# Co-attention's features computed tile by tile inside its loop, and the overflow experts' loads spread over several turns of SyncE's queue

## The chip, the cores and the metric

The kernel runs on one core of one Trainium2 chip. The metric is device time in microseconds, the median of three executions. In this text a core has five engines with a queue each: TensorE (PE: matmuls, transposes), VectorE (DVE), ScalarE (ACT), GpSimd (POOL) and SyncE (SP), which here only issues DMAs. Each engine works its own queue strictly in order and waits on semaphores where the code says so.

## The reference, cut to what matters

The model is a four-stage network on 1024 tokens of 128 features: cross attention over 6404 context rows with 16 heads, a feed-forward stage with 31 routed experts and a shared one, a co-attention with the same context, and a feed-forward stage with 32 routed experts (one per token) and a shared one. The change touches the third stage and the fourth. The third, with `hc` the 1024 normalised tokens ("queries" below) and `hq` the 6404 context rows:

```python
Sim = (hc @ w1)[:, :, None] + (hq @ w2)[:, None, :] + einsum('bid,bjd->bij', hc * w3, hq) + b_sim[0]
A = softmax(Sim, axis=2)
hq_hat = einsum('bij,bjd->bid', A, hq)
Batt = softmax(max(Sim, axis=2), axis=1)
hc_bar = einsum('bi,bid->bd', Batt, hc)[:, None, :]
feats = concatenate([hc, hq_hat, hc * hq_hat, hc * broadcast(hc_bar)], axis=-1)
x = x + (feats @ W_qv + b_qv)
```

The fourth normalises `x`, takes for each token the largest of 32 logits `x @ gate_w`, scales the token by the sigmoid of it, sends it through that expert (`silu(g) * u @ down`) and adds the shared expert:

```python
topk_val = max(logits); scores = sigmoid(topk_val)[:, None]; xs = x * scores
order = argsort(topk_ids); sorted_x = xs[order]
d = grouped_mm(silu(g) * u, routed_down_w, tokens_per_expert)
return shared_out + d[argsort(order)]
```

## The kernel before, in words

All 1024 tokens stay in SBUF as 8 tiles of 128 (`TT = 8`). In the co-attention each tile `q` is a turn of `co_tile(q, more)`, written once for every engine. The context is cut into 13 chunks of 512 keys (`STEPS = 13`, the last one has 260). Per chunk `c` PE computes the scores of the next tile (`similar(q + 1, c)`, L877), transposes the exponentials of this one (`turn_probs`, L885) and multiplies the chunk before by the context (`weigh_context`, L896, which adds up in PSUM bank 4). ACT takes the exponential (L1191) and copies the next tile's scores out (L1179). DVE copies the transposed exponentials out of PSUM (L1456) and takes a maximum over the next tile's scores (L1436). At the end of a tile DVE adds up the denominators, inverts (L1464, L1466) and writes the tile's `hq_hat` into `res` (L1471, semaphore `hq_ready`). The last tile (`more` false) has no next tile, so its steps lack `similar`, the score copy and the maximum.

What stands behind the last tile is one chain, on all 8 tiles at once: DVE and POOL form the softmax over the queries (L1482 to L1489, two all-reduces on POOL, one exponential on ACT, L1202), PE forms `hc_bar` (L925), DVE folds it into the first block of `W_qv` (L1493, `wf_ready`), PE transposes `res` (L606), ACT copies it to `turned` (L1042), DVE multiplies by `xnT` (L1496), PE makes 24 matmuls in three blocks of weights (L934 to L936), DVE adds them to `x_nat` (L1498), `layernorm(x_nat)` follows (L1257 to L1267, with a square root on ACT, L1049), PE transposes `xn` and forms the 32 logits per token (L944), and DVE takes the maximum and its place (L1508 to L1517: `gates`). A second DVE chain (L1526 to L1555) then gives every token its slot, POOL scatters the tokens to `xs_sorted` in DRAM (L589), and PE works the shared expert meanwhile (L952 to L960).

The routed experts follow as 39 tiles of 128 sorted tokens (`tiles1`): 32, one for each expert, and 7 (`extra1`) overflow tiles, whose expert is read from `tile_expert` at run time (L311). Per tile PE does a transpose (L986), four matmuls (L1002) two tiles behind and two (L1011) four tiles behind. SP loads the sorted tokens in 10 groups `g` of 4 tiles (`load_tokens(g)`, L486; `XS_GROUP = 4`) into 8 slots and stores finished outputs in groups of 4 (`store_outputs`, L491). In turn `g == 4`, between the token load and the store, it loads the seven overflow experts (three DMAs of 128 KB each, L459 to L461) into slots that the first seven tiles have left. POOL gathers the outputs at the end (L596), DVE adds them (L1596), and SP writes `out`.

## Time and profile before

| what | us |
|---|---|
| median of 3 executions | 1811.47 (1809.13 to 1811.84) |
| the profiled execution's own time | 1811.99 |
| its span in the profile | 1810.2 |
| PE busy / DVE / ACT / POOL | 1693.2 / 1285.2 / 1128.6 / 65.5 |
| co-attention, one turn of `co_tile` (start of L877 at 1584.93 to the next tile's at 1613.49) | 28.56 |
| end of the last tile's matmuls to `gates` done | 1660.6 to 1694.85 |
| first to last of the 39 expert tiles on PE | 1719.66 to 1792.26 |

Of each row in the trace below the first number is the start in microseconds from the span's start, the second the duration; "x8" means that eight instructions of the kind are merged into one row. A 128x128 float32 matmul is two instructions in the trace, a transpose is one. The bracket at a row's end tells how long the engine had been idle and what ended that. The granted clock (PEclk) is 1.00 at 2.4 GHz and 0.50 at 1.2 GHz.

### The profile page before, as it was taken

To read this page: it belongs to the slowest core of one execution; us is meant where nothing else is said; L and a number is where in the kernel's file an instruction comes from. 1 tells how busy PE (TensorE), PEld (TensorE's weight loads), DVE (VectorE), ACT (ScalarE), POOL (GpSimd) and SP (SyncE) were. 2 spreads that over 40 slices of the span, in tenths; PEclk is the share of its full clock that TensorE was granted. 3 is DMA by queue.
4 is the path that set the end of the run, shared out by engine and by line. 5 is a ranking of instruction groups with operands and counts; after the bars stand their busy time and mean duration, and the time that the engine had idled before them with its cause. 6 is when DMAs were issued, how large, how long until landed. Compare 5 with 4: busy or idle time off the path is not lost.

```text
span 1810.2 us, 27143 instructions
## 1 busy us (share of the span) xinstructions
PE 1693.2 (94%) x9704; PEld 713.8 (39%) x9705; DVE 1285.2 (71%) x1754; ACT 1128.6 (62%) x2271; POOL 65.5 (4%) x267
## 2 busy tenths in 40 slices
PE   4799999999999999999999999999699899998575
PEld 2422222222222222222222222422577577777475
DVE  5978888888888888888888888772366656664522
ACT  3467777777777777777777777678233455554132
POOL 1000000000000000000000000000000000000101
PEclk8899999999999999999999999999599899998788
DMA  3141120210201202102022020003011500004042
GB/s 110 29 44 16 15 25 5 28 21 9 25 13 20 25 4 27 18 13 25 8 24 25 5 26 6 3 1 130 15 39 39 152 1 1 1 1 140 24 114 73
DMA packets 65576, 58.83 MB, mean 32 GB/s; under 512 B 13209, under 2 KB 61801, under 8 KB 63833
## 3 DMA queue, kind: packets, MB, share of 16 engines
q1 hardware_dynamic: 63779, 55.67, 15.8%
q8 instruction: 77, 1.26, 0.3%
q0 software_dynamic: 512, 1.05, 0.2%
q10 hardware_dynamic: 1152, 0.39, 0.2%
q14 instruction: 56, 0.46, 0.1%
HBM read 31.22 MB, written 6.30 MB: 21 GB/s over the span
## 4 chain that ended last, share of the span: by engine, by line
PE 84%; issue 6%; DVE 4%; ACT 2%; DMA 1%; POOL 1%; SPq 0%; POOLq 0%; ACTq 0%; DVEq 0%
PE ps L736 23%; PE ps L729 21%; PE ps L655 19%; PE ps L896 5%; PE ps L877 5%; PE ps L839 3%; PE ps L816 3%; PE ps L885 2%; ACT probs L1124 1%; DVE step_max L1321 1%; PE ps L671 1%; PE ps L606 1%; POOL xs_sorted L589 0%; PE ps L758 0%; DVE xn L1267 0%
## 5 line engine op out<-in xcount | busy, mean ns | idle before, releaser
L1321 DVE TENSOR_REDUCE step_max<-ps 128x2 f32<-128x1024 f32 (+1 forms) x832 | 963.2, 1200 | 212.9 <-PE ps L655 212.8
L1124 ACT ACTIVATE probs<-ps 128x512 f32<-128x512 f32 x1632 | 842.4, 606 | 285.0 <-PE ps L729 284.9
L655 PE MATMUL ps<-kbufs,qbufs 75*128 75x512 bf16 (+1 forms) x1664 | 493.1, 378 | 17.0 <-DVE step_max L1321 10.6
L729 PE MATMUL ps<-qbufs,kbufs 78*128 78x512 bf16 x1632 | 499.8, 383 | 3.3 <-ACT probs L1124 1.4
L736 PE MATMUL ps<-probs,v 128*9 128x512 f32 x3264 | 436.1, 596 | 0.0
L729 PEld LDWEIGHTS ps<-qbufs,kbufs 78*128 78x128 bf16 x1632 | 124.1, 97 | 534.2 <-ACT probs L1124 424.8
L655 PEld LDWEIGHTS ps<-kbufs,qbufs 75*128 75x128 bf16 x1664 | 162.0, 98 | 175.2 <-issue 18.4
L1456 DVE COPY probs<-ps 128x512 f32<-128x512 f32 (+1 forms) x104 | 69.8, 671 | 85.1 <-PE ps L885 85.1
L736 PEld LDWEIGHTS ps<-probs,v 128*9 128x9 f32 x3264 | 49.5, 88 | 168.5 <-ACT probs L1124 143.6
L1179 ACT COPY k_parts<-ps 128x512 f32<-128x512 f32 (+1 forms) x104 | 59.1, 569 | 82.9 <-PE ps L877 82.7
L896 PE MATMUL ps<-kbufs,probs 128*128 128x128 f32 (+1 forms) x816 | 109.0, 277 | 0.1
L877 PE MATMUL ps<-c_T,ew 128*128 128x512 f32 (+1 forms) x208 | 104.0, 592 | 0.6 <-ACT k_parts L1179 0.6
L1410 DVE SCALAR_TENSOR_TENSOR res<-ps,gcol,res 128x128 f32<-128x128 f32 x256 | 72.0, 344 | 43.1 <-PE ps L839 21.3
L896 PEld LDWEIGHTS ps<-kbufs,probs 128*128 128x128 f32 (+1 forms) x816 | 99.8, 192 | 1.5 <-DVE probs L1456 0.3
L1164 ACT ACTIVATE probs<-ps,b1s 128x512 f32<-128x512 f32 x64 | 44.0, 687 | 73.7 <-PE ps L816 73.7
L1191 ACT ACTIVATE probs<-k_parts,nmax 128x512 f32<-128x512 f32 (+1 forms) x104 | 73.6, 707 | 14.4 <-DVE nmax L1441 9.4
L839 PEld LDWEIGHTS ps<-kbufs,probs 128*128 128x128 f32 x512 | 68.8, 196 | 32.7 <-issue 32.6
L1436 DVE TENSOR_REDUCE chunk_max<-k_parts 128x1 f32<-128x512 f32 (+1 forms) x104 | 68.1, 656 | 7.5 <-ACT k_parts L1179 7.5
L839 PE MATMUL ps<-kbufs,probs 128*128 128x128 f32 x512 | 69.3, 280 | 0.7 <-ACT probs L1164 0.7
L885 PEld LDWEIGHTS ps<-ident,probs 128*128 128x128 f32 (+1 forms) x408 | 49.6, 140 | 50.0 <-ACT probs L1191 26.3
L816 PE MATMUL ps<-xnT,kbufs 128*128 128x512 f32 x128 | 68.8, 620 | 0.0
L885 PE MATMUL ps<-ident,probs 128*128 128x128 f32 (+1 forms) x408 | 62.1, 274 | 2.4 <-ACT probs L1191 1.5
(251 smaller groups left out, 768.1 us busy)
## 6 DMA issues: line engine op xcount, KB each, us to landing
kbufs<-k_parts SPq DMA_DIRECT2D x45, 306.0 KB
kbufs<-in_L_ffn_We_dram SPq DMA_DIRECT2D x62, 64.0 KB, 1.9
xs_sorted<-zeros SPq DMA_DIRECT2D x1, 2496.0 KB, 17.2
kbufs<-in_ctx_dram SPq DMA_DIRECT2D x2, 1152.0 KB
qbufs<-q_parts SPq DMA_DIRECT2D x96, 24.0 KB
k_parts<-xs_sorted SPq DMA_DIRECT2D x9, 256.0 KB, 3.1
kbufs<-in_ctx_dram SPq DMA_DIRECT2D x2, 1024.0 KB, 10.0
v<-L_ffn_routed_gate_w_dram SPq DMA_DIRECT2D x16, 128.0 KB, 2.5
```

The source lines that it names most:

```text
L655: last = pe.matmul(ps[:, 3 + t, 0:w], qbuf[n % 3][0:ROW_SHIFT, t * P:(t + 1) * P], kbuf[h % 3][0:ROW_SHIFT, s * BANK:s * BANK + w], start= ...
L729: pe.matmul(ps[:, bank_of(place), :], kbuf[(n // 2) % 3][0:ROWS, t * P:(t + 1) * P], qbuf[n % 3][0:ROWS, :], start=True, stop=True).then_i ...
L736: pe.matmul(ps[j * STRIP:j * STRIP + DV, 7, :], v9[:, t, n // 2, :], probs[:, (KT * n + t) % SLOTS, :], start=(t < 4), stop=(t >= KT - 4), ...
L816: pe.matmul(ps[:, half, :], w1s[:, slot, :], xnT[:, half * HALF:(half + 1) * HALF], start=True, stop=True)\
L839: last = pe.matmul(ps[:, 2 + half, t * P:(t + 1) * P], hid[half][:, t * P:(t + 1) * P], w2s[:, slot, :], start=True, stop=True)
L877: pe.matmul(ps[:, c % 2, 0:width(c)], ew[:, :], c_T[:, c * BANK:c * BANK + width(c)], start=True, stop=True)\
L885: last = pe.transpose(ps[0:w, 2 + c % 2, k * P:(k + 1) * P], probs[:, c % 2, k * P:k * P + w], ident[:, :])
L896: last = pe.matmul(ps[:, 4, 0:P], probs[0:w, 2 + c % 2, k * P:(k + 1) * P], c_nat[0:w, 4 * c + k, :], start=(c == 0 and k == 0), stop=(c = ...
L1124: act.activation(probs[:, u % SLOTS, :], ps[:, bank_of(place), :], ACT.Exp, scale=SCALE)\
L1191: act.activation(probs[:, c % 2, 0:w], sims[:, c * BANK:c * BANK + w], ACT.Exp, bias=nmax1[:, 0:1], accum_out=dens[:, c:c + 1]).then_inc(S ...
L1321: dve.tensor_reduce(step_max[:, n % 2, 2 * pair:2 * pair + 2, s], ps[:, 3 + 2 * pair:5 + 2 * pair, 0:w], AX.X, ALU.max)\
L1410: last = dve.scalar_tensor_tensor(out=res[:, tt, :], in0=ps[:, 2 + half, t * P:(t + 1) * P], scalar=gcol[:, k, tt:tt + 1], in1=res[:, tt, ...
```

## The change

In the co-attention every engine's `co_tile(q)` also does the features of tile `q - 1`: PE transposes its `hq_hat` at chunk 3 (`turn_co`) and multiplies by the second and third block of `W_qv` at chunk 6 (`features`); DVE copies and multiplies after chunk 4 (`multiply_co`) and adds to `x_nat` after chunk 7 (`add_features`). In the last tile the softmax over the queries is done between the chunks (`attend_queries` on DVE, the exponential on ACT at chunk 4, `attended` on PE at chunk 8), and PE makes the eight matmuls of the first block at chunk 11 (`own_features`). DVE adds all those after chunk 12 and takes the statistics of tiles 0 to 6 before it writes the last tile's `hq_hat`. Behind the loop stand the last tile's features, a normalisation in two parts (0 to 6, then 7), and the logits, their maxima and `gates` in two halves of four tiles. In SP's loop over groups the seven overflow experts are loaded two by two in turns `g` = 3, 4, 5 and one in 6.

```diff
@@ SP
-                if g == 4:
+                if g == 3:
                     sp.wait_ge(S["experts_ready"], 1)
-                    for i in range(extra1):
+                for i in range(2 * (g - 3), min(2 * (g - 2), extra1)):
+                    if i >= 0:
                         sp.wait_ge(S["down_done"], i + 1)
                         load_expert(slots_early[i], of_tile(i), extra_loaded[i])
                 store_outputs((g - 2) * XS_GROUP, (g - 1) * XS_GROUP)
@@ PE
+            def turn_co(q):
+                pe.wait_ge(S["hq_ready"], q + 2)
+                if q >= 4:
+                    pe.wait_ge(S["hqt_copied"], q - 3)
+                pe.transpose(ps[:, 6, q % 4 * P:(q % 4 + 1) * P], res[:, q, :], ident[:, :]).then_inc(S["hqt_ready"], 1)
+
+            def features(q):
+                cut = slice(q * P, (q + 1) * P)
+                pe.wait_ge(S["prod_ready"], q + 1)
+                if q >= 4:
+                    pe.wait_ge(S["ft_added"], q - 3)
+                dst = ps[:, 7, q % 4 * P:(q % 4 + 1) * P]
+                pe.matmul(dst, turned[:, cut], w_feat[:, 1, :], start=True, stop=False)
+                pe.matmul(dst, acc_sb[:, cut], w_feat[:, 2, :], start=False, stop=True).then_inc(S["ft_ready"], 1)
+
+            def own_features():
+                pe.wait_ge(S["wf_ready"], 1)
+                pe.wait_ge(S["sim_copied"], STEPS * TT + 2)
...
                     if c:
                         weigh_context(q, c - 1)
+                    if q and c == 3:
+                        turn_co(q - 1)
+                    if q and c == 6:
+                        features(q - 1)
+                    if not more and c == 8:
+                        attended()
+                    if not more and c == 11:
+                        own_features()
                 weigh_context(q, STEPS - 1)
...
+            turn_co(TT - 1)
+            features(TT - 1)
@@ DVE
+            def multiply_co(q):
+                cut = slice(q * P, (q + 1) * P)
+                dve.wait_ge(S["hqt_ready"], q + 1)
+                dve.tensor_copy(turned[:, cut], ps[:, 6, q % 4 * P:(q % 4 + 1) * P]).then_inc(S["hqt_copied"], 1)
+                dve.wait_ge(S["hqt_copied"], q + 1)
+                dve.tensor_tensor(acc_sb[:, cut], xnT[:, cut], turned[:, cut], ALU.mult).then_inc(S["prod_ready"], 1)
+
+            def add_features(q):
+                dve.wait_ge(S["ft_ready"], q + 1)
+                link(dve.tensor_tensor(x_nat[:, q, :], ps[:, 7, q % 4 * P:(q % 4 + 1) * P], x_nat[:, q, :], ALU.add))
+                dve.sem_inc(S["ft_added"], 1)
...
                     if more:
                         chunk_maximum(q + 1, c)
+                    if q and c == 4:
+                        multiply_co(q - 1)
+                    if q and c == 7:
+                        add_features(q - 1)
+                    if not more:
+                        attend_queries(c)
...
                 if more:
                     row_maximum(q + 1)
+                else:
+                    spread_of(x_nat, 0, TT - 1)
...
-            layernorm(x_nat)
+            variances(0, TT - 1)
+            multiply_co(TT - 1)
+            deviate(x_nat, 0, TT - 1, 0, 4)
+            add_features(TT - 1)
+            spread_of(x_nat, TT - 1, TT)
+            variances(TT - 1, TT)
+            for t in range(4, TT - 1):
+                dve.tensor_scalar(xn[:, t, :], x_nat[:, t, :], mean_var[:, t, 0:1], rstd[:, 1, t:t + 1], ALU.subtract, ALU.mult)
+            deviate(x_nat, TT - 1, TT, TT - 1, TT)
```

PE's queue at the end of the last tile, before: the context products (L896), then `hc_bar` (L925), all transposes of `res` (L606) and the 24 feature matmuls, of which the first three stand here.

```order
L896 MATMUL ps<-kbufs,probs 128x128 x4
L885 MATMUL ps<-ident,probs 128x128 x2
L885 MATMUL ps<-ident,probs 4x128
L896 MATMUL ps<-kbufs,probs 128x128 x7
L925 MATMUL ps<-small,xn 128x1 x8
L606 MATMUL ps<-ident,res 128x128 x8
L934 MATMUL ps<-w_feat,xnT 128x128
L935 MATMUL ps<-w_feat,turned 128x128
L936 MATMUL ps<-w_feat,acc_sb 128x128
```

The same place of PE's queue now (L897 is `weigh_context`, L886 `turn_probs`, L935 `own_features`, L914 `turn_co`, L922 and L923 `features`, L968 the transposes of `xn`, L973 the logits).

```order
L897 MATMUL ps<-kbufs,probs 128x128 x4
L935 MATMUL ps<-w_feat,xnT 128x128 x8
L886 MATMUL ps<-ident,probs 128x128 x2
L886 MATMUL ps<-ident,probs 4x128
L897 MATMUL ps<-kbufs,probs 128x128 x7
L914 MATMUL ps<-ident,res 128x128
L922 MATMUL ps<-w_feat,turned 128x128
L923 MATMUL ps<-w_feat,acc_sb 128x128
L968 MATMUL ps<-ident,xn 128x128 x8
L973 MATMUL ps<-w_gate,xnT 128x32 x8
```

The first block's eight matmuls stand ahead of the last chunk; behind it one transpose and two matmuls are left where 8 transposes and 24 matmuls stood.

DVE's queue from the fold of `hc_bar` to the normalised tokens, before:

```order
L1493 SCALAR_TENSOR_TENSOR w_feat<-w_feat,small 128x128
L1496 TENSOR_TENSOR acc_sb<-xnT,turned 128x1024
L1498 TENSOR_TENSOR x_nat<-ps,x_nat 128x1024
L1257 BN_STATS stats<-x_nat 128x6 x8
L1260 BN_AGGR mean_var<-stats 128x2 x8
L1262 TENSOR_SCALAR rstd<-mean_var 128x8
L1265 RECIPROCAL rstd<-rstd 128x8
L1267 TENSOR_SCALAR xn<-x_nat,mean_var,rstd 128x128 x8
```

DVE's queue now, from the last chunk's copy (L1554) to the add of the last tile's features (L1518); L1543 adds the first block's products, L1575 writes the last tile's `hq_hat`:

```order
L1554 COPY probs<-ps 4x128
L1543 TENSOR_TENSOR x_nat<-ps,x_nat 128x1024
L1566 TENSOR_REDUCE small<-dens 128x1
L1568 RECIPROCAL small<-small 128x1
L1486 BN_STATS stats<-x_nat 128x6 x7
L1575 TENSOR_SCALAR res<-ps,small 128x128
L1492 BN_AGGR mean_var<-stats 128x2 x7
L1494 TENSOR_SCALAR rstd<-mean_var 128x7
L1512 COPY turned<-ps 128x128
L1514 TENSOR_TENSOR acc_sb<-xnT,turned 128x128
L1502 RECIPROCAL rstd<-rstd 128x7
L1504 TENSOR_SCALAR xn<-x_nat,mean_var,rstd 128x128 x4
```

The add and the statistics of seven tiles moved ahead of the last tile's `hq_hat` (L1575), and with it ahead of everything that PE still has to do.

SP's queue after the first three token loads, before:

```order
L491 DMA y_sorted<-kbufs 128x4x128
L486 DMA k_parts<-xs_sorted 128x4x128
L491 DMA y_sorted<-kbufs 128x4x128
L486 DMA k_parts<-xs_sorted 128x4x128
L311 TENSOR_LOAD tile_expert
L311 ISA x2
L459 ISA
L459 DMA v<-in_L_ffn_routed_gate_w_dram 128x256
```

SP's queue now, from the same first row:

```order
L491 DMA y_sorted<-kbufs 128x4x128
L486 DMA k_parts<-xs_sorted 128x4x128
L311 TENSOR_LOAD tile_expert
L311 ISA x2
L459 ISA
L459 DMA v<-in_L_ffn_routed_gate_w_dram 128x256
L460 DMA v<-in_L_ffn_routed_up_w_dram 128x256
L461 DMA v<-in_L_ffn_routed_down_w_dram 128x2x128
```

The first overflow expert stands one store and one token load earlier, and after every second expert a store and a token load now come in between; before, all seven stood in a row ahead of them.

## Rows read from the trace of the kernel before

**Rows 1.** Windows (PE, PEld, DVE, ACT, POOL busy; granted clock, DMA share, GB/s):

```profile
1643.00:1658.00 15.00, 14.87 (x132) 14.42 (x131) 8.00 (x12) 8.86 (x24) 0.00 (x0) 1.00 0.61 177
1660.60:1694.85 34.25, 22.14 (x101) 19.27 (x100) 12.56 (x79) 7.24 (x12) 0.77 (x2) 0.65 0.25 74
1747.85:1758.80 10.95, 0.00 (x1) 0.00 (x1) 0.62 (x2) 0.00 (x0) 0.00 (x0) 0.68 0.77 219
```

**Rows 2.** Timeline, PE and DVE, one steady step of the loop:

```profile
1587.92 1.06 PE L896 MATMUL ps<-kbufs,probs 128*128 128x128 f32 x8
...
1590.11 1.06 PE L896 MATMUL ps<-kbufs,probs 128*128 128x128 f32 x8
1590.32 0.69 DVE L1456 COPY probs<-ps 128x512 f32<-128x512 f32 x1 [0.91 <-PE ps L885]
...
1590.92 0.68 DVE L1436 TENSOR_REDUCE chunk_max<-k_parts 128x1 f32<-128x512 f32 x1
```

**Rows 3.** Chain of work that ended last, the last tile's steps (start, duration, what):

```profile
1655.80 0.44 PE ps L885 x4
1656.24 0.89 PE ps L896 x8
...
1658.79 1.84 PE ps L896 x14
```

**Rows 4.** Timeline, DVE and PE, from the last tile to gates:

```profile
1658.82 0.43 DVE L1456 COPY probs<-ps 128x256 f32<-128x256 f32 x1 [0.53 <-PE ps L885]
...
1660.72 0.35 DVE L1471 TENSOR_SCALAR res<-ps,small 128x128 f32<-128x128 f32 x1 [1.02 <-PE ps L896]
...
1663.75 3.57 PE L925 MATMUL ps<-small,xn 128*128 128x1 f32 x16 [3.14 <-DVE small L1489]
...
1679.48 1.22 DVE L1498 TENSOR_TENSOR x_nat<-ps,x_nat 128x1024 f32<-128x1024 f32 x1 [8.47 <-PE ps L936]
1680.85 1.65 DVE L1257 BATCH_NORM_STATS2 stats<-x_nat 128x6 f32<-128x128 f32 x8
...
1683.89 2.14 DVE L1267 TENSOR_SCALAR xn<-x_nat,mean_var,rstd 128x128 f32<-128x128 f32 x8
...
1686.08 1.97 PE L606 MATMUL ps<-ident,xn 128*128 128x128 f32 x8 [6.64 <-DVE xn L1267]
...
1687.87 3.62 PE L944 MATMUL ps<-w_gate,xnT 128*128 128x32 f32 x16
...
1691.54 0.42 DVE L1508 COPY lg<-ps 128x256 f32<-128x256 f32 x1 [5.17 <-PE ps L944]
...
1694.56 0.29 DVE L1517 TENSOR_SCALAR gates<-lg 128x256 f32<-128x256 f32 x1
```

**Rows 5.** Timeline, SP, the experts' loop:

```profile
1737.32 0.51 SPq L486 DMA_DIRECT2D k_parts<-xs_sorted  x1
1739.27 0.38 SPq L459 DMA_DIRECT2D v<-L_ffn_routed_gate_w_dram  x1
...
1742.68 0.38 SPq L461 DMA_DIRECT2D v<-L_ffn_routed_down_w_dram  x1
...
1755.20 0.50 SPq L486 DMA_DIRECT2D k_parts<-xs_sorted  x1
```

**Rows 6.** Timeline, PE, the experts' loop around its wait:

```profile
1741.89 0.27 PE L986 MATMUL ps<-ident,k_parts 128*128 128x128 f32 x1
...
1746.24 0.27 PE L986 MATMUL ps<-ident,k_parts 128*128 128x128 f32 x1
...
1758.80 0.48 PE L986 MATMUL ps<-ident,k_parts 128*128 128x128 f32 x1 [10.95 <-DMA k_parts<-xs_sorted]
...
1764.78 0.27 PE L986 MATMUL ps<-ident,k_parts 128*128 128x128 f32 x1
```

**Rows 7.** Line L486, the token loads: issue to landing:

```profile
DMA to landing us min/median/max: 2.7/3.0/4.0
```

**Rows 8.** Timeline, PE, first routed tile:

```profile
1719.66 0.66 PE L986 MATMUL ps<-ident,k_parts 128*128 128x128 f32 x2 [3.91 <-DMA k_parts<-xs_sorted]
```

More of the change, by code:

```diff
@@ L1195, in co_tile @@
                         copy_sims(q + 1, c)
+                    elif c == 4:
+                        act.wait_ge(S["gneg_ready"], 1)
+                        act.activation(small[:, 16:24], row_max[:, :], ACT.Exp, bias=small[:, 12:13], accum_out=small[:, 10:11])\
+                           .then_inc(S["bexp_ready"], 1)
             for q in range(TT - 1):
@@ new lines, in _, with deviate @@
+            normed = [3]
+            def deviate(src, a, b, lo, hi):
+                normed[0] += 1
+                dve.wait_ge(S["std_ready"], normed[0])
+                link(dve.reciprocal(rstd[:, 1, a:b], rstd[:, 0, a:b]))
+                for t in range(lo, hi):
+                    last = dve.tensor_scalar(xn[:, t, :], src[:, t, :], mean_var[:, t, 0:1], rstd[:, 1, t:t + 1],
+                                             ALU.subtract, ALU.mult)
+                last.then_inc(S["xn_ready"], 1)
+                dve.wait_ge(S["xn_ready"], normed[0])
```

139 lines of the change are left out of this document (76 added, 63 removed).

## Prediction, made before the changed kernel was run

> **What bounds the kernel now.** I read the windows first. In the co-attention's last tile PE is busy for 14.87 of 15.00 us at the granted clock 1.00; in the 34.25 us between that tile's last matmul and the finished `gates` it is busy for 22.14 at a mean clock of 0.65; and in the experts' loop there are 10.95 us in which it does nothing [rows 1]. So three places matter: the loop, where PE's own work is the time, the chain behind it, where one engine at a time works, and one hole in the experts' loop.
>
> Second, the timeline of one steady step. The context products start at 1587.92 and again at 1590.11: 2.19 us a step. DVE copies at 1590.32 and is done with its maximum at 1591.60, so it has 0.91 us left until its next copy at 1592.51 [rows 2]. In the last tile a step is four transposes (0.44) and eight product instructions (0.89), 1.33 us, with nothing between them on the chain of waits [rows 3]. That also prices PE at full clock: 0.11 us an instruction, hence 0.11 for a 128x128 transpose and 0.22 for a 128x128 matmul.
>
> Third, SP's row of issues against PE's. PE takes a tile's transpose every 1.45 us (1741.89 to 1746.24 is three) and then waits for a token load until 1758.80; three tiles after that it stands at 1764.78 [rows 6]. That load was issued at 1755.20, because SP had been issuing the seven overflow experts since 1739.27 [rows 5].
>
> **Part 1: what comes into the loop.** Per tile one transpose and two matmuls on PE, 0.11 + 0.44 = 0.55 us. PE has no idle time there, so all of it lengthens the loop; tile 0's share stands in tile 1's turn, so there are seven turns: 3.9 us. In the last tile come the eight matmuls of `own_features`, 1.8 us, and the sixteen instructions of `attended`. Those took 3.57 us, but at half clock behind an idle PE [rows 4]; inside the loop the clock is 1.00 [rows 1], so I take half, 1.8, with 3.6 as the other end. Together 7.5 us (up to 9.3).
>
> DVE's part in a step is a 128x128 copy and a product, later an add. The nearest row is 0.35 us for 128x128 out of PSUM [rows 4]: at most 0.70 at chunk 4, 0.35 at chunk 7. It fits into the 0.91 us left [rows 2], so it costs nothing. In the last tile a step has 1.33 - 0.69 = 0.64 us left; `multiply_co` may miss that by a few hundredths once, and the next step gives it back. `attend_queries` never waits long: POOL's and ACT's results are two or more chunks old. If this cover were gone, the price would be what DVE overruns, 0.1 us a tile.
>
> Against this change speaks a rule of the Trainium skill (VectorE: DVE Perf Modes, section on the TRN2 errata): each instruction on SBUF data pays a fixed latency, so many small tiles pay it many times. The rows agree, as the add of 1024 elements took 1.22 us and a step of 128 took 0.35, eight of which would be 2.8 [rows 4]. By that rule the features' DVE work more than doubles; by the rows of the step the surplus lies in DVE's idle time, and the sum stays as it is.
>
> **Part 2: the chain behind the loop.** I count from the start of DVE's copy of the last chunk, 1658.82 before. Then `gates` were done at 1694.56 + 0.29 = 1694.85, which is 36.0 us later [rows 4].
>
> Now, in DVE's order. The two copies of the last chunk take about 0.6 (estimate from the 0.43 of the first, with a second small one). The add of the first block takes 1.37 from its start to the next (1679.48 to 1680.85), two small steps on the sums 0.4 (estimate), the statistics of seven tiles 7/8 of 1.65, that is 1.45: 3.85. Only then comes the last tile's `hq_hat`, 0.35: done at 4.2, where it was done at 2.25 before (1660.72 + 0.35) [rows 4]. So the change puts 1.95 us in front of the item everything waits for; it gets them back because the add and the statistics are no longer behind it.
>
> From the end of the statistics (1682.50) to the first scaling (1683.89) passed 1.39 us, with the aggregates, ACT's root and the reciprocal [rows 4]. Here the copy and the product (0.65) come in between, partly under ACT's root: 5.9. Four scalings, half of 2.14: 7.0. Add, statistics and variance of the last tile, about 1.05: 8.05. Three more scalings 0.8, then reciprocal and the last scaling 0.6: 9.45, when the last tokens are normalised. The last tile's two matmuls on PE (0.9 at half clock) end near 6.7 and are hidden.
>
> PE's first four transposes run from 7.0, the last four from 9.45; half of 1.97 makes 10.4. The sixteen logit instructions took from 1687.87 to about 1691.5 at half clock; I take the same here, since PE again had little to do before: 13.9. The first half of the logits is ready at 12.2. From the first copy of the logits to `gates` DVE needed 3.31 us for all eight tiles [rows 4]. For four it lies between half, 1.65, and the whole, 3.3; I take 2.0, as the larger share of these steps goes by tile. First half 12.3 to 14.3, second to 16.3.
>
> So the chain is 16.3 instead of 36.0, less 19.7; minus 7.5 in the loop: **12.2 us gained**, between about 9 (logit halves at 3.3 each and `attended` at 3.6) and 14 (logits at full clock, 1.7 less). PE's first shared matmuls precede the rank matmuls and end 1 us later against `gates` than before; DVE has 2 us of other work there. Behind that nothing is changed: PE waited 3.91 us for the first routed tokens [rows 8], so it covers a shared expert that ends a little later.
>
> **Part 3: the spread loads.** In the queue before, a token load at 1737.32 was followed by the first two experts, the second's last DMA ending at 1743.06: 5.74 us for a token load and two experts [rows 5]. A turn of four tiles is 4 x 1.45 = 5.8 us [rows 6]. The store adds 0.4, so SP is late by at most 0.4 us in a turn, and mostly waits for the outputs anyway. Group 4's tokens were issued at 1737.32 and first used at 1741.89, 4.57 us later [rows 5, 6]; they take 2.7 to 4.0 us [rows 7]. 4.57 - 0.4 is still 4.2. So no wait is left, and the tile at 1764.78 stands at 1746.24 + 4 x 1.45 = 1752.04: **12.7 us gained**, 10.95 of it the hole and 1.8 the slow clock behind it (0.68 over the hole [rows 1], and the first transpose took 0.48 against 0.27 [rows 6]). The overflow experts are needed at tile 32, some 15 us after the last is now issued.
>
> The Trainium skill (DMA: Bandwidth & Descriptors, section on queues, rings and completion order) says that each DMA engine takes the descriptors of one ring in order. A token load would then queue behind six expert loads; rival A prices that from rows.
>
> **The sum.** 12.2 + 12.7 = 24.9 us. The profiled execution took 1811.99, so 1787.1; it lies 0.5 above the median of 1811.47, so for the median I say 1786.5.
>
> **The rivals.**
> A, token loads land late. Ring order would do it: six loads of 128 KB at the 219 GB/s of the hole [rows 1] are 3.6 us, ahead of the 3.0 of a load [rows 7]: 6.6 against 4.2, so 2.4 us missing in each of three turns, 7.2: 1794. Against it: in the old queue the load at 1755.20 stood behind seven experts and still let PE go at 1758.80, 3.6 us later [rows 5, 6], because SP issues no faster than the engines move. Some of it (1 us a turn) would be 1789.5.
> B, the hole returns whole, since the reads of `tile_expert` hold SP as long as before: 1786.5 + 12.7 = 1799. Against it: five of seven are now separated by stores.
> C, the chain behind the loop is longer than my count by 4 us, as each hand-over between engines costs more than the rows show or PE's clock stays low into the experts: 1790.5. For it: a count of some twenty steps. Against it: all but two of them are from rows.
> D, slower. The place is the two new waits of DVE in the loop (chunks 4 and 7): DVE waits for PE's new transpose, and PE's next products wait for DVE's copy. If each wait broke the pipeline for one step of 2.19, seven tiles would lose 7 x 2 x 2.19 = 31 us: 1817. It decides from 24.9 / 7 = 3.6 us a tile. Against it: the transposes stand a whole step ahead of the copy that waits for them.
>
> **How the numbers follow.** Forecast 0.66 (1783 to 1789), A 0.13, C 0.11, B 0.04, D 0.03, and 0.03 for a gain of more than 29 us. Of A about two thirds and all of C lie below 1793. Range 1782.5 to 1793 leaves out B, D, the larger gain, a third of A and a little of the forecast: some 0.15 to 0.2. A measurement of this kernel can tell about 0.2%, 3.6 us; all but D lie beyond that on the fast side, and I leave 0.02 for no difference.
>
> **What would show it.** PE's hole before the transpose at tile 20 gone, token loads landing before the transposes of tiles 16, 20 and 24, all later tiles at 1.45. `co_tile` turns 0.55 us longer (29.1) without new idle time on PE. The last tile 4.1 us longer. From the last copy of a chunk to `gates` 16 us. It would be wrong with a token wait in turns 4 to 6, PE idle inside `co_tile`, or `attended` at more than 1.8 us.

## The result, and the profile after

The changed kernel takes **1784.42 us** (median of 4 runs, 1783.7 to 1784.9), the kernel before 1811.56 (4 runs, 1809.13 to 1811.84). The ratio is **0.9858, 95% interval 0.9842 to 0.9875**: 1.4% faster, 27.1 us. The forecast was 1786.5, with a range of 1782.5 to 1793. The profiled execution took 1783.7 us with a span of 1781.9, against 1811.99 and 1810.2 before.

The windows of the changed kernel come first, as in [rows 1]: 15 us of the last tile, the stretch from the copy of its last chunk to the finished `gates`, and two turns of the experts' loop in which overflow experts are loaded. The last line is the kernel before, from the same copy to `gates`. Columns: PE, PEld, DVE, ACT and POOL busy, granted clock, DMA share, GB/s.

```profile
1646.00:1661.00 15.00, 15.00 (x138) 15.00 (x137) 7.88 (x19) 8.33 (x21) 0.39 (x1) 1.00 0.50 145
1663.88:1679.71 15.83, 11.42 (x46) 8.64 (x45) 12.12 (x68) 3.77 (x7) 0.00 (x0) 0.61 0.53 156
1722.15:1733.58 11.43, 11.33 (x102) 11.14 (x102) 4.85 (x16) 4.86 (x16) 0.00 (x0) 1.00 0.85 242
```

```profile
1658.82:1694.85 36.03, 23.92 (x114) 20.75 (x112) 13.41 (x83) 7.24 (x12) 0.77 (x2) 0.67 0.28 82
```

The last tile still fills PE at clock 1.00, although it now holds more work. The stretch behind it was 36.03 us and is 15.83. DVE was busy for 13.41 of the 36.03 and is busy for 12.12 of the 15.83, so it now idles for 3.7 us instead of 22.6: it is the waits that went, and hardly any of DVE's work. The 10.95 us without PE have no counterpart: while the loads run at 242 GB/s, PE is busy for 11.33 of 11.43 us.

**The loop.** The chain of waits has the new transpose once per tile. One steady step on DVE's timeline then stands beside [rows 2], with the step in which DVE also multiplies the features:

```profile
1593.22 0.11 PE ps L914
...
1622.33 0.11 PE ps L914
```

```profile
1592.37 0.69 DVE L1552 COPY probs<-ps 128x512 f32<-128x512 f32 x1 [0.91 <-PE ps L886]
...
1595.87 0.28 DVE L1512 COPY turned<-ps 128x128 f32<-128x128 f32 x1
1596.18 0.29 DVE L1514 TENSOR_TENSOR acc_sb<-xnT,turned 128x128 f32<-128x128 f32 x1
...
1596.86 0.69 DVE L1552 COPY probs<-ps 128x512 f32<-128x512 f32 x1 [0.38 <-PE ps L886]
```

The tile takes 29.11 us (1622.33 - 1593.22), 0.55 more than the 28.56 before. With both new operations in its step DVE still waits 0.38 us for PE, so the 0.91 of a plain step did cover them.

**The last tile** on the chain of waits: `attended` (L928) took 1.68 and `own_features` (L935) 1.79, both at full clock; in [rows 4] the first took 3.57.

```profile
1656.00 1.68 PE ps L928 x16
...
1661.73 1.79 PE ps L935 x16
```

**The chain behind it**, timeline of DVE, ACT and PE, beside [rows 4]:

```profile
1663.88 0.42 DVE L1552 COPY probs<-ps 128x256 f32<-128x256 f32 x1 [2.31 <-PE ps L886]
...
1664.42 1.20 DVE L1543 TENSOR_TENSOR x_nat<-ps,x_nat 128x1024 f32<-128x1024 f32 x1
...
1666.05 1.46 DVE L1486 BATCH_NORM_STATS2 stats<-x_nat 128x6 f32<-128x128 f32 x7
...
1667.54 0.35 DVE L1575 TENSOR_SCALAR res<-ps,small 128x128 f32<-128x128 f32 x1
...
1669.24 1.11 DVE L1504 TENSOR_SCALAR xn<-x_nat,mean_var,rstd 128x128 f32<-128x128 f32 x4
...
1672.49 0.35 DVE L1504 TENSOR_SCALAR xn<-x_nat,mean_var,rstd 128x128 f32<-128x128 f32 x1
...
1672.90 1.11 PE L968 MATMUL ps<-ident,xn 128*128 128x128 f32 x4 [1.37 <-DVE xn L1504]
...
1673.81 3.46 PE L973 MATMUL ps<-w_gate,xnT 128*128 128x32 f32 x16
...
1675.66 0.29 DVE L1598 COPY lg<-ps 128x128 f32<-128x128 f32 x1 [2.82 <-PE ps L973]
...
1679.48 0.23 DVE L1607 TENSOR_SCALAR gates<-lg 128x128 f32<-128x128 f32 x1
```

From 1663.88 to 1679.48 + 0.23 = 1679.71 is 15.83 us, where it was 36.0.

**The experts' loop**: the first routed tile and the only late one, tile 16, on PE's timeline (beside [rows 6, 8]), and two of SP's token loads (beside [rows 5]); the last line is the landing of L486 (beside [rows 7]).

```profile
1704.60 0.41 PE L1016 MATMUL ps<-ident,k_parts 128*128 128x128 f32 x2 [4.53 <-DMA k_parts<-xs_sorted]
...
1724.75 0.27 PE L1016 MATMUL ps<-ident,k_parts 128*128 128x128 f32 x1
1726.46 0.33 PE L1016 MATMUL ps<-ident,k_parts 128*128 128x128 f32 x1
```

```profile
1722.15 0.50 SPq L486 DMA_DIRECT2D k_parts<-xs_sorted  x1
...
1733.58 0.50 SPq L486 DMA_DIRECT2D k_parts<-xs_sorted  x1
```

```profile
DMA to landing us min/median/max: 2.8/3.1/4.3
```

Tile 16 comes 1.71 us after its predecessor instead of 1.45, 0.26 late. Its tokens were issued at 1722.15, 4.05 us before its turn (1724.75 + 1.45 = 1726.20), and the slowest landing of this trace took 4.3. From tile 4 on every other step is at the pace, but for 0.07 us right behind tile 16.

**Where the 28.3 us between the two traces lie** (1810.2 - 1781.9), by the starts of four instructions and the end of `gates` in each. The co-attention's `similar` is the first start in these two rows of the line view, before and after:

```profile
L877 PE MATMUL ps<-c_T,ew x208: 382/593/1201, 1427.6 to 1639.5; 128*128 128x512 f32 x96, 128*128 128x260 f32 x8
```

```profile
L878 PE MATMUL ps<-c_T,ew x208: 382/592/1201, 1425.4 to 1640.5; 128*128 128x512 f32 x96, 128*128 128x260 f32 x8
```

| stretch | before | after | gained |
|---|---|---|---|
| start to the co-attention's first `similar` | 1427.6 | 1425.4 | 2.2 |
| from there to DVE's copy of the last chunk | 231.2 | 238.5 | -7.3 |
| from there to `gates` | 36.0 | 15.8 | 20.2 |
| from there to the first routed tile | 24.8 | 24.9 | -0.1 |
| first to last routed tile | 66.9 | 53.8 | 13.1 |
| from there to the end | 23.7 | 23.5 | 0.2 |

The co-attention's part is rows two to four, 292.1 against 279.2, 12.9 us (before rounding); the experts' is 13.1. The 2.2 of the first row are in code that the change doesn't touch; the next section says what they are.

### The profile page after: what moved, and what is told of

Its sections match the earlier page's. It is cut to its first block, busy times and chain, and to the rows that moved or that the text cites. A ratio compares the mean times of both kernels' runs of the same rounds, so it can differ in the third digit from the quotient of the medians.

```text
span 1781.9 us, 27189 instructions
## 1 busy us (share of the span) xinstructions
PE 1682.7 (94%) x9704; PEld 705.5 (40%) x9705; DVE 1291.0 (72%) x1782; ACT 1127.1 (63%) x2270; POOL 65.5 (4%) x267
## 3 DMA queue, kind: packets, MB, share of 16 engines
q0 software_dynamic: 512, 1.05, 0.2%
## 4 chain that ended last, share of the span: by engine, by line
PE 85%; issue 6%; DVE 5%; ACT 2%; DMA 1%; POOL 1%; SPq 0%; POOLq 0%; ACTq 0%; DVEq 0%
PE ps L737 23%; PE ps L730 21%; PE ps L656 19%; PE ps L897 5%; PE ps L878 5%; PE ps L840 3%; PE ps L817 3%; PE ps L886 2%; ACT probs L1154 1%; DVE step_max L1352 1%; PE ps L672 1%; POOL xs_sorted L590 0%; PE ps L759 0%; DMA ident<-diagonal 0%; ACT probs L1221 0%
## 5 line engine op out<-in xcount | busy, mean ns | idle before, releaser
L897 PE MATMUL ps<-kbufs,probs 128*128 128x128 f32 (+1 forms) x816 | 109.0, 277 | 0.1
L897 PEld LDWEIGHTS ps<-kbufs,probs 128*128 128x128 f32 (+1 forms) x816 | 99.8, 191 | 1.5 <-DVE probs L1552 0.3
L886 PEld LDWEIGHTS ps<-ident,probs 128*128 128x128 f32 (+1 forms) x408 | 49.6, 140 | 50.0 <-issue 25.9
L886 PE MATMUL ps<-ident,probs 128*128 128x128 f32 (+1 forms) x408 | 62.1, 274 | 2.4 <-ACT probs L1221 1.5
```

What stands on the lines that cost most here:

```text
L886: last = pe.transpose(ps[0:w, 2 + c % 2, k * P:(k + 1) * P], probs[:, c % 2, k * P:k * P + w], ident[:, :])
L897: last = pe.matmul(ps[:, 4, 0:P], probs[0:w, 2 + c % 2, k * P:(k + 1) * P], c_nat[0:w, 4 * c + k, :], start=(c == 0 and k == 0), stop=(c = ...
```

## The experiments

Two executions of the same program differ by up to 2 us in when they reach the co-attention, ahead of the change (first experiment), so the effects below are read from two stretches of each trace: **co**, from the first `similar` to the first routed tile's transpose (292.1 before, 279.2 after), and **tok**, from that to the last routed tile's transpose (66.9 and 53.8).

**Both kernels again**, unchanged.

> The kernel before, word for word, for a second trace. Theory: the 2.2 us that separate the two first traces at the start of the co-attention come and go from execution to execution, so this trace begins its co-attention somewhere within 3 us of 1427.6 (for instance at 1425 to 1430). Rival: the change moves them (another layout of the instructions), then this one begins at 1427.6 within 0.3 and the changed kernel's second trace at 1425.4 within 0.3.

> The changed kernel, word for word, for a second trace. Theory: its co-attention begins within 3 us of 1425.4, not at the same place, and from that begin to the span's end it takes 356.5 us within 0.7 as in its first trace. Rival (layout of the instructions): 1425.4 within 0.3.

Measured: 1809.06 us, co 291.8, tok 66.3; and 1784.96 us, co 279.2, tok 53.6. This time it was the kernel before that reached the co-attention early (1425.7) and the changed one late (1426.8). Part of the difference arises in the attention stage. Its score matmuls in the changed kernel, line view (duration ns, first and last start), first execution and then the second, each with the window from 90 to 112 us:

```profile
L730 PE MATMUL ps<-qbufs,kbufs x1632: 377/379/391, 94.8 to 1260.0; 78*128 78x512 bf16 x182
...
90.00:112.00 22.00, 20.06 (x118) 7.43 (x116) 18.13 (x17) 15.69 (x30) 0.00 (x0) 1.00 0.46 50
```

```profile
L730 PE MATMUL ps<-qbufs,kbufs x1632: 377/379/634, 92.2 to 1260.4; 78*128 78x512 bf16 x182
...
90.00:112.00 22.00, 20.37 (x100) 6.83 (x104) 15.29 (x14) 14.41 (x28) 0.00 (x0) 0.84 0.50 54
```

1165.2 us from the first to the last in one, 1168.2 in the other; the kernel before had 1168.4 and 1165.2. The windows show where the 3 us go: near the start of the stage PE waits 1.4 us for ACT, and behind that wait the granted clock stays at 1.00 in the short execution and is about 0.5 from 95 to 102 us in the long one. But the long one had also begun its scores 2.6 us sooner, so that it ended them only 0.4 us later; another 1.0 came between the scores and the co-attention. Over all the runs of this text the co-attention begins between 1422.8 and 1429.5, though their code is the same up to there. So the start of the co-attention tells nothing of the change, and the 2.2 us of the table are not its gain.

**The spread alone**, in the kernel before.

```diff
                 load_tokens(g)
-                if g == 4:
+                if g == 3:
                     sp.wait_ge(S["experts_ready"], 1)
-                    for i in range(extra1):
+                for i in range(2 * (g - 3), min(2 * (g - 2), extra1)):
+                    if i >= 0:
                         sp.wait_ge(S["down_done"], i + 1)
```

> The kernel before with nothing changed but SP's loop (overflow experts two a turn in turns 3 to 6). Theory (the hole is SP's issue time, parts 3 and 2 add up): 12.7 us under the kernel before, so about 1798.8; PE's hole ahead of tile 20's transpose gone, one slip of at most 0.4 us allowed; 39 tiles from 1719.7 to about 1779.5 in the trace. Rival A (token loads queue behind expert loads in the rings): two or three holes of 2.4 us each, 1801 to 1806. Rival B (the hole returns elsewhere whole): 1811.

Measured (5 rounds): 1798.18 us median (6 runs), 1809.88 before (11 runs), ratio 0.9933, 95% 0.9918 to 0.9949. Co is 291.9, unchanged; tok is 54.4, less 12.4 than in the first trace of the kernel before and 11.9 less than in its second. The hole is gone: the one wait of PE for a DMA that the view of these transposes still counts is the first tile's. Tile 20 comes 0.28 us late, in a trace whose slowest token load took 4.6 us to land.

**The co-attention alone**: the changed kernel with the old block of loads.

```diff
                 load_tokens(g)
-                if g == 3:
+                if g == 4:
                     sp.wait_ge(S["experts_ready"], 1)
-                for i in range(2 * (g - 3), min(2 * (g - 2), extra1)):
-                    if i >= 0:
+                    for i in range(extra1):
                         sp.wait_ge(S["down_done"], i + 1)
```

> The changed kernel with SP's loop as before, so the co-attention part alone. Theory: 12.9 us under the kernel before (15.1 us that the two traces differ by at the first routed tile, less the 2.2 us by which the changed kernel's trace already was ahead before the co-attention began, in code that the change doesn't touch): about 1798.6, and the hole of 10.9 us back at tile 20. If those 2.2 us belong to the change: 1796.4. If my own sum for this part is right to the tenth: 1799.3.

Measured (5 rounds): 1797.71 us (6 runs), ratio 0.9931, 95% 0.9916 to 0.9946; co 279.2, tok 66.0. Its PE timeline has the hole again, and one slow step of 2.79 us behind it:

```profile
1740.97 0.47 PE L1015 MATMUL ps<-ident,k_parts 128*128 128x128 f32 x1 [11.03 <-DMA k_parts<-xs_sorted]
1743.76 0.27 PE L1015 MATMUL ps<-ident,k_parts 128*128 128x128 f32 x1
```

The two halves gain 11.7 and 12.2 us by the medians; together 23.9. Each of the two intervals is some 3 us wide on either side, so this doesn't contradict the 27.1 of the whole. By the traces' stretches they add up closely: 12.9 in co, 12.4 in tok.

**Which engine sets the chain: `hq_hat` of the last tile first.** DVE's add and statistics of seven tiles go behind it, where the prediction said that the delay of `hq_hat` is given back.

```diff
-                if c == 12:
-                    dve.wait_ge(S["own_ready"], 1)
-                    link(dve.tensor_tensor(x_nat[:, :, :], banks2(0), x_nat[:, :, :], ALU.add))
...
-                else:
-                    spread_of(x_nat, 0, TT - 1)
                 dve.wait_ge(S["hq_read"], STEPS * q + STEPS + 2)
...
+            dve.wait_ge(S["own_ready"], 1)
+            link(dve.tensor_tensor(x_nat[:, :, :], banks2(0), x_nat[:, :, :], ALU.add))
+            spread_of(x_nat, 0, TT - 1)
             dve.sem_inc(S["hd_ready"], 2)
```

> The changed kernel, but DVE writes the last tile's attended row (the item that PE waits for) first, and adds the first block's products and takes the statistics of tiles 0 to 6 only after it. Measured in the trace from the first score matmul of the co-attention to the first routed tile's transpose (279.2 us in both traces of the changed kernel). Theory (behind the loop DVE's own queue is the time, so what stands in front of the row is no loss): slower by about 1.2 us, 280.4, as DVE now idles from its last copy (done at 1664.49 in the first trace) until PE's last product (1665.67). Rival (the 1.95 us that my prediction put in front of the row are a true delay, PE's turn is the time): faster by 1.2 to 1.9, 277.3 to 278.

Measured (one run): 1790.26 us, co 280.3, so 1.1 longer. DVE's timeline:

```profile
1668.08 0.43 DVE L1549 COPY probs<-ps 128x256 f32<-128x256 f32 x1 [2.32 <-PE ps L886]
...
1669.98 0.35 DVE L1570 TENSOR_SCALAR res<-ps,small 128x128 f32<-128x128 f32 x1 [1.02 <-PE ps L897]
1670.25 1.21 DVE L1579 TENSOR_TENSOR x_nat<-ps,x_nat 128x1024 f32<-128x1024 f32 x1
...
1674.54 1.11 DVE L1504 TENSOR_SCALAR xn<-x_nat,mean_var,rstd 128x128 f32<-128x128 f32 x4
```

DVE stands still for 1.02 us until PE's last context product, and then has the add and the statistics to do: the scaling starts 6.46 us after the copy of the last chunk (1668.08) instead of 5.36. In the changed kernel the add fills that wait. DVE's queue is the time here, and the order of the change is the better one. Of the rest of the 5.8 us on this run's time, 4.1 lie ahead of the co-attention, which it reached at 1429.5, and 1.0 in tok (54.8), where the first routed tiles ran at the lower clock.

**The statistics alone behind `hq_hat`** (the add stays in front).

```diff
-                else:
-                    spread_of(x_nat, 0, TT - 1)
                 dve.wait_ge(S["hq_read"], STEPS * q + STEPS + 2)
...
             dve.sem_inc(S["hd_ready"], 2)
+            spread_of(x_nat, 0, TT - 1)
```

> The changed kernel, with only the statistics of tiles 0 to 6 moved behind the last tile's attended row; the add stays in front. Same measure, 279.2 now. Theory (DVE bound): unchanged, 279.2 within 0.3. Rival (PE's turn is the time): faster by the 1.46 us that the seven statistics take, 277.7.

Measured (one run): 1782.92 us, co 279.1, the same. `hq_hat` starts 1.49 us sooner (2.17 against 3.66 after the copy) and nothing comes of it, since the statistics follow before the scaling. It is the counterpart of the run above: an order with no new wait in it costs nothing.

**The logits whole.** The changed kernel with one copy, one selection and one `gates` for all eight tiles (short here: PE's signal and DVE's code; the waits on the counts go from 2 to 1).

```diff
-                if t % 4 == 3:
-                    last.then_inc(S["lg1_ready"], 1)
+            last.then_inc(S["lg1_ready"], 1)
...
-            for half in range(2):
-                cut = slice(4 * half, 4 * half + 4)
-                dve.wait_ge(S["lg1_ready"], half + 1)
-                link(dve.tensor_copy(lg[:, cut, 0:E1], ps[:, 4 + half, 0:P].rearrange("p (t e) -> p t e", e=32)))
+            dve.wait_ge(S["lg1_ready"], 1)
+            link(dve.tensor_copy(lg[:, :, 0:E1], ps[:, 4, 0:TT * 32].rearrange("p (t e) -> p t e", e=32)))
```

> The changed kernel, with the logits' maxima and gates taken in one pass over eight tiles as before the change, instead of two halves. Same measure, 279.2 now. PE's last logit matmul ended at 1677.27 in the first trace; one pass takes 3.31 us (kernel before), so gates at 1680.65 instead of 1679.7: theory 280.2, one us slower. Rival (two halves cost as much in fixed steps as they overlap): 279.2.

Measured (one run): 1783.11 us, co 280.0, 0.8 longer. DVE's timeline has the copy 1.7 us later against the end of the transposes, and one pass of 3.31 us instead of two of 2.07 and 2.06:

```profile
1674.65 0.42 DVE L1595 COPY lg<-ps 128x256 f32<-128x256 f32 x1 [4.53 <-PE ps L973]
...
1677.67 0.29 DVE L1604 TENSOR_SCALAR gates<-lg 128x256 f32<-128x256 f32 x1
```

From the copy of the last chunk (1661.17) to `gates` it takes 16.79 us instead of 15.83, 0.96 more, as expected; that stretch is 15.82 or 15.83 in every other trace in which its code is as in the changed kernel. So the halves are worth about 0.8 us in co, the smallest part of the change. Tok is 55.0, 1.2 longer, mostly since the first routed tiles ran at the lower clock; whether that goes with the edit is not shown, as the kernel before has either clock there from one execution to the next. The run's time is still below the changed kernel's median, since it reached the co-attention at 1422.8 and not at 1425.4, ahead of all that differs.

**Three experts a turn** instead of two.

```diff
-                for i in range(2 * (g - 3), min(2 * (g - 2), extra1)):
+                for i in range(3 * (g - 3), min(3 * (g - 2), extra1)):
```

> The changed kernel, with three overflow experts in each of SP's turns 3 and 4 and one in turn 5 (now two, two, two, one). Measured from the first routed tile's transpose to the last one's (53.8 and 53.6 us in the changed kernel). Theory (a token load waits for SP to have issued what stands ahead of it, 2.07 us an expert): the token load of group 4 is issued 2.07 us later, that of group 5 later again; PE waits about 2.3 us before tile 16 and 1.8 before tile 20, 57.9 in all, 58.5 with a slower clock behind the waits. Rival (SP's issue is not it, the rings' content is, and the bytes are the same): no more than 0.3 a turn, 54.3.

Measured (one run): 1793.69 us, co 279.5, tok 61.1: 7.3 longer, and 2.6 above the larger of the two times expected for it. PE's timeline, and SP's:

```profile
1727.38 0.27 PE L1016 MATMUL ps<-ident,k_parts 128*128 128x128 f32 x1
1730.05 0.33 PE L1016 MATMUL ps<-ident,k_parts 128*128 128x128 f32 x1 [1.05 <-DMA k_parts<-xs_sorted]
...
1734.46 0.27 PE L1016 MATMUL ps<-ident,k_parts 128*128 128x128 f32 x1
1739.50 0.47 PE L1016 MATMUL ps<-ident,k_parts 128*128 128x128 f32 x1 [3.43 <-DMA k_parts<-xs_sorted]
1742.33 0.42 PE L1016 MATMUL ps<-ident,k_parts 128*128 128x128 f32 x1
1745.11 0.31 PE L1016 MATMUL ps<-ident,k_parts 128*128 128x128 f32 x1
```

```profile
1726.85 0.51 SPq L486 DMA_DIRECT2D k_parts<-xs_sorted  x1
...
1731.45 1.86 SPq L461 DMA_DIRECT2D v<-L_ffn_routed_down_w_dram  x1
...
1735.93 0.50 SPq L486 DMA_DIRECT2D k_parts<-xs_sorted  x1
```

SP takes 9.08 us from one token load to the next (1735.93 - 1726.85), against the 5.8 of a turn. The waits of 1.05 and 3.43 make PE's steps 1.22 and 3.59 too long, and after the second the next two steps are 2.83 and 2.78 us at the lower clock, 1.38 and 1.33 more: 7.5 in all. The first wait is smaller than expected because its load landed in 3.2 us and not in 4.3, as in the changed kernel's first trace; it was issued 2.07 us later against its tile, as the theory has it. The tail at the lower clock was put down at 0.6 us and cost 2.7, and one issue took 1.86 us instead of 0.38. The load at 1735.93 let PE go at 1739.50, 3.57 us later, within the landings of the changed kernel (2.8 to 4.3). So here it is the time at which SP issues that sets the hole, not what is queued ahead of the load.

**One expert a turn**, from the turn before on.

```diff
-                if g == 3:
+                if g == 2:
                     sp.wait_ge(S["experts_ready"], 1)
-                for i in range(2 * (g - 3), min(2 * (g - 2), extra1)):
+                for i in range(g - 2, min(g - 1, extra1)):
```

> The changed kernel, with one overflow expert in each of SP's turns 2 to 8. Measured from the first routed tile's transpose to the last one's, 53.8 and 53.6 us in the changed kernel. Theory: in the changed kernel's first trace the tokens of group 4 were issued at 1722.15, right behind two experts and a store, and landed 4.3 us later, so that PE's transpose of tile 16 came 0.26 us late; with one expert a turn SP waits for outputs again and the slip is gone: 53.4. Rival (the slip is the load's own spread of 2.7 to 4.0 us): 53.7, no change beyond 0.1.

Measured (3 rounds): 1785.0 us (4 runs, 1784.83 to 1785.93), ratio 0.9859, 95% 0.9842 to 0.9875; tok 53.5. From tile 4 on every step is 1.45, and the slip at tile 16 is gone. But it is absent from the second trace of the changed kernel too (tok 53.6, with two experts a turn), so this run doesn't show that the spread cured it. It was worth 0.3 us at most, and the time doesn't show it.

**A version without the multiplication ahead of the ranks.** Between `gates` and the scatter DVE spends 1.22 us on `res` = tokens times score, which only the scatter needs. POOL is idle, so I gave it to POOL.

```diff
+            pool.wait_ge(S["score1_ready"], 1)
+            pool.tensor_tensor(res[:, :, :], xn[:, :, :],
+                               small[:, 48:56].rearrange("p (t a) -> p t a", a=1).to_broadcast([P, TT, DIM]), ALU.mult)\
+                .then_inc(S["xs_ready"], 1)
             pool.wait_ge(S["xs_zeroed"], 16)
...
-            dve.wait_ge(S["score1_ready"], 1)
-            dve.tensor_tensor(res[:, :, :], xn[:, :, :],
```

> The changed kernel, with the scaling of the tokens by their score (1.22 us on DVE between gates and the slot chain) done by POOL, which is idle there. Measured from the co-attention's first score matmul to the first routed tile's transpose, 279.2 us in the changed kernel. Theory: DVE's chain from gates to the slots is the time up to the scatter and gets 1.2 us shorter, POOL's 2.3 us (its add of the same shape in the kernel before took 2.34) end long before the slots: 278.0. Rival (POOL's and DVE's work on SBUF get in each other's way, or the rank matmuls come last instead): 279.0 or more.

Measured (3 rounds): 1784.24 us (4 runs, 1783.5 to 1787.63), ratio 0.9853, 95% 0.9837 to 0.987; co 279.4. Nothing gained. Timeline of DVE and POOL:

```profile
1681.25 0.23 DVE L1611 TENSOR_SCALAR gates<-lg 128x128 f32<-128x128 f32 x1
...
1682.73 1.90 POOL L587 TENSOR_TENSOR res<-xn,small 128x1024 f32<-128x1024 f32 x1 [30.70 <-ACT small L1243]
...
1683.22 1.48 DVE L1611 TENSOR_SCALAR gates<-lg 128x128 f32<-128x128 f32 x1
```

The first half's `gates` took 0.23 us, the second half's 1.48: it ended at 1684.70, just behind POOL's multiplication (1684.63). DVE waited inside the instruction for as long as it would have multiplied.

**The same, but POOL starts behind `gates`**, and DVE's three memsets go ahead of the logits.

```diff
+            pool.wait_ge(S["score1_ready"], 1)
+            pool.wait_ge(S["gates1_ready"], 2)
...
+            dve.memset(scans[0][:, 0:pad], 0.0)
+            dve.memset(scans[1][:, 0:pad], 0.0)
+            dve.memset(count[:, 0, :], 0.0)
             for half in range(2):
```

> The scaling of the tokens on POOL again, but POOL waits for gates first, and DVE's three zero fills, which stood in the slot chain, go ahead of the logits. In the run before, DVE's last step of gates (0.23 us alone) began during POOL's multiplication and ended with it, 1.48 us later. Theory (a DVE step of that kind waits while POOL's multiplication runs, additions and reductions don't): behind gates only additions and reductions of DVE fall into POOL's 1.9 us, so the full 1.2 us appear; from the co-attention's first score matmul to the first routed tile 278.0 (279.2 in the changed kernel, 279.4 in the run before). Rival (any DVE step waits for POOL): 279.4 again.

Measured (one run): 1788.79 us, co 279.1, tok 55.4. In co nothing is gained: DVE is no longer held up, but a new wait stands where the multiplication was (timeline, DVE, POOL and PE):

```profile
1682.59 1.91 PE L988 MATMUL ps<-xnT,k_parts 128*128 128x512 f32 x2
...
1683.07 0.23 DVE L1615 TENSOR_SCALAR gates<-lg 128x128 f32<-128x128 f32 x1
...
1683.46 2.06 POOL L588 TENSOR_TENSOR res<-xn,small 128x1024 f32<-128x1024 f32 x1 [31.50 <-DVE gates L1615]
...
1684.30 0.86 PE L1004 MATMUL ps<-gates,kbufs 128*128 128x256 f32 x2
...
1685.27 1.76 DVE L1626 TENSOR_TENSOR kbufs<-ps,kbufs 128x32 f32<-128x32 f32 x8 [1.06 <-PE ps L1004]
```

PE's rank matmuls (L1004) stand behind the first shared matmuls (L987, L988), which run at half clock (0.50 from 1680.7 to 1684.5). DVE now waits 1.06 us for them. The multiplication had been the cover of just this wait.

The 1.6 us more in tok come from a token load, and so bear on the spread: with two experts a turn, as in the changed kernel, tile 24 had to wait for its tokens. PE's timeline:

```profile
1743.14 0.33 PE L1021 MATMUL ps<-ident,k_parts 128*128 128x128 f32 x1 [1.55 <-DMA k_parts<-xs_sorted]
```

The tile before it stands at 1739.98, so the step is 1.71 us too long. SP had issued the load at 1737.61, 3.82 us before the tile's turn, and it took 5.5 us to land, the slowest of all the traces; the median of that trace is 3.1. At the median it would have been in time. SP was a little late here (an issue of 1.04 us in the turn before), but most of this wait is the landing's own. Why this load was slow stays open.

**Both extras together**: POOL behind `gates`, and one expert a turn.

> As scale_late, and one overflow expert in each of SP's turns 2 to 8. Theory: 278.0 to the first routed tile, 53.5 from there to the last tile's transpose, 1.3 to 1.4 us less than the changed kernel over both, about 1783. Rival: 279.4 and 53.7, no gain.

Measured (5 rounds): 1782.7 us (5 runs, 1781.97 to 1783.76), ratio 0.9844, 95% 0.9827 to 0.986; co 279.0, tok 53.6. Its median lies 1.7 below the changed kernel's, but the intervals of the two ratios overlap almost wholly, and the two stretches differ by 0.2 each: I can't tell it from the changed kernel.

## Why the prediction came out as it did

**The loop, 7.5 us.** Measured 7.3 by the copies of the last chunk. The 0.55 a tile, `attended` at about half of its old duration and `own_features` at 1.8 all stand in the trace (0.55, 1.68 and 1.79). DVE's part fitted into its wait, with 0.38 us left.

**The chain behind the loop, 16.3 us.** Measured 15.8. The steps one by one, us after the copy of the last chunk starts:

| step | predicted | measured |
|---|---|---|
| `hq_hat` done | 4.2 | 4.0 |
| first scaling starts | 5.9 | 5.4 |
| last tokens normalised | 9.45 | 9.0 |
| last transposes end | 10.4 | 10.1 |
| first copy of the logits starts | 12.3 | 11.8 |
| logit matmuls end | 13.9 | 13.4 |
| `gates` done | 16.3 | 15.8 |

The count has every step in its place, and it was 0.5 us too long by the first scaling; from there on it stays within 0.2 us of that. The mis-sized terms are the add of the first block, put down at 1.37 us and 1.23 long (1664.42 to 1665.65), and the part between `hq_hat` and the scaling, 1.70 put down and 1.35 measured (1667.89 to 1669.24), where ACT's root lay wholly under DVE's copy and product. The two estimates at the head, 1.0 us together, were 0.94. One sum on record is off: with logit halves at 3.3 us each and `attended` at 3.6 the gain of this part would have been 12.2 - 2.6 - 1.8 = 7.8 us and not about 9; the stated range holds that too.

**That the delay of `hq_hat` is given back** was a reason of the prediction and not only a number. The two orders tried confirm it: the one without a new wait leaves co as it was (279.1), and the one that leaves the 1.02 us wait for PE open costs 1.1.

**The logit halves.** Put down at 2.0 us each, measured 2.07 for the first (1675.66 to 1677.73) and 2.06 for the second. Undone, they cost 0.8.

**"PE's first shared matmuls end 1 us later; DVE has 2 us of other work there."** That was right, and there is less to spare than the 2 us suggest. The rank matmuls start 0.92 us behind `gates` (1680.63), where they started 0.15 behind (1695.00). The stretch from `gates` to the first routed tile stayed (24.8 and 24.9), and the run with the multiplication on POOL behind `gates` shows a wait of 1.06 in its place.

**The spread, 12.7 us.** Measured 12.4 alone and 13.1 in the whole, both against the first trace of the kernel before. In the whole the first routed tiles also start at the higher clock (0.41 for the first two transposes, against 0.66 in [rows 8] and in the kernel with the spread alone): from the first tile to the sixth pass 5.66 us, and 6.26 with the spread alone. That is the 0.6 between the two, and it can't be put down to the change, as the second trace of the unchanged kernel before has 0.41 there too.

**"So no wait is left"** is the step that missed, by little in the changed kernel. The prediction left 4.2 us for a load that takes at most 4.0; at tile 16 it was 4.05 for one of 4.3, hence 0.26 late, and a token wait in turns 4 to 6 was among its own signs of being wrong. In the run with POOL behind `gates`, whose SP loop is that of the changed kernel, it was 3.82 for one of 5.5, and cost 1.71. So two experts a turn leave no room for a slow landing.

**The rivals.** A (late token loads) cost the changed kernel no more than the 0.26; its landings were 2.8 to 4.3 us while two turns moved 242 GB/s. In one turn of one other run with two experts a turn it did happen, in the one with POOL behind `gates` (1.71 us). The Trainium skill (DMA: Bandwidth & Descriptors, section "Queues, rings and completion order") says that each engine consumes descriptors in ring order, and rival A built on that 6.6 us for a load behind six others. No trace has that in every turn: the slowest landing of the changed kernel was 0.3 us above the old one, and with three experts a turn, so nine matrices ahead, it was 3.6 us and the lateness SP's. B (the hole returns whole) is excluded by every run with the spread. C (a longer chain) had the wrong sign. D (two waits of DVE break the pipeline) is excluded by the 0.38 us that DVE still waits for PE.

**The sum, 24.9 us.** By stretches it is 25.9 (12.9 and 13.1, before rounding), and by medians 27.1. One microsecond of the miss of two is in the stretches: 0.2 in the loop, 0.5 in the chain, and 0.3 in the spread, which the clock of the first routed tiles gave. The other lies outside the stretches. When an execution reaches the co-attention varies by more than that (1422.8 to 1429.5), but that it fell so in the unprofiled runs is not shown. The sizes of the parts are only as sure as single traces: against the second trace of the kernel before, the spread alone is worth 11.9 and not 12.4.

The rule of the Trainium skill (VectorE: DVE Perf Modes, section on the TRN2 errata) that many small tiles cost DVE more was put down to idle time: DVE is busy for 18.00 of the 29.10 us of a tile (windows of the changed kernel), and the tile's length went up by PE's 0.55 alone. The two rows with which the prediction backed it both read PSUM. The changed kernel has rows of SBUF data: 0.29 us for the product of 128x128 (L1514) and 1.22 for one of 128x1024 (L1609), against 8 x 0.29 = 2.3, so they agree.

## What to carry to other kernels

Work that sits in a chain of single engines behind a loop can be worth several times its price in the loop: here 7.3 us of PE time at full clock went with 20.2 off a chain in which PE's mean clock was 0.65 [rows 1] and mostly one engine worked. (About 1 of the 20.2 is the logits' halves; how much the new order of DVE's work gives by itself was not tried.) Move it where the engine that pays has the slack, and read that slack per step from the wait in front of its next copy. When something in a chain is to be taken off, ask first what it covers: the multiplication of 1.22 us, taken off DVE in two ways, came back once as a stall of DVE against POOL and once as a wait for PE. And a queue that is only just in time on the usual durations will miss now and then: compare its margin with the slowest issue and the slowest landing on record, not with the median.

## What the runs showed of the hardware

- **DVE and POOL.** A small DVE instruction went from 0.23 to 1.48 us while POOL multiplied for 1.90 us, and ended with it. The Trainium skill (SBUF — State Buffer, section "SBUF: two separate sides") tells of a port pair of DVE and GpSimd that one of them holds for its whole instruction while the other blocks; the row agrees. DVE's instructions on logits around it kept their 0.18 us (L1609 at 1683.00), so not every one is held.
- **The same code at two lengths.** From its first score matmul to its last the attention stage took 1165.1 to 1165.2 us in six of the fourteen traces, 1168.1 to 1168.4 in seven and 1169.9 in one, in both kernels and in the variants. The six have a granted clock of 1.00 from 90 to 112 us. The seven have 0.84, with a stretch at 0.5 of some 7 us that begins behind PE's wait of 1.4 us for ACT; in the one of 1169.9 the clock is 0.50 from 97 to 106 us. What decides whether the clock falls behind that wait stays open.
- **The clock of the first routed tiles.** Behind an idle stretch of 3.3 to 4.9 us PE's first two transposes took 0.66 us in four traces and 0.41 to 0.45 in the others, and both in the unchanged kernel before. The length of the idle stretch does not order them: 0.41 behind 3.96 and 4.5 us, 0.66 behind 3.9 and 4.9.
- **Issues on SP.** Most issues of an expert's matrix took 0.33 to 0.47 us, but in eleven of the fourteen traces at least one took 0.6 to 1.9 us: 1.86 above, 1.63 in the block of the kernel before, 1.46 in that of the run with the co-attention alone. A queue that is planned to be just in time has to bear one of these.
